# Batch 0 cut into three blocks, rankings spread to the end, one setup step moved

## The edit

Batch 0 is cut into three blocks, of tiles 0 to 3, 4 and 5, and 6 and 7; all other batches keep two. The jobs of its first two blocks come first, one block after the other; those of its third block are interleaved with batch 1's first block, as the second block's were before. That makes 17 blocks and 68 jobs in place of 16 and 64. The four-row setup on VectorE, which waits for all weights, leaves the end of the first tile's ranking and gets a planned time of 52 us. Rankings are planned 10.6 us apart up to tile 2, 16 us up to tile 11, and then evenly until shortly before the end of the gathers. In a job of two tiles, the row of maxima goes out in four transfers, one for each expert.

```diff
-    SPLIT = [[(0, 4), (4, 8)] for b in range(B)]
+    SPLIT = [[(0, 4), (4, 6), (6, 8)] if b == 0 else [(0, 4), (4, 8)] for b in range(B)]
+    HALVES = [(0, 4), (4, 8)]
...
-    JOBS = [(0, n) for n in range(NH)]
+    JOBS = [(f, n) for f in range(len(SPLIT[0]) - 1) for n in range(NH)]
     for b in range(B):
         for n in range(NH):
-            JOBS.append((2 * b + 1, n))
+            JOBS.append((last_block[b], n))
             if n < LAG and b > 0:
-                JOBS.append((2 * b, NH - LAG + n))
+                JOBS.append((first_block[b], NH - LAG + n))
             elif n >= LAG and b + 1 < B:
-                JOBS.append((2 * b + 2, n - LAG))
+                JOBS.append((first_block[b + 1], n - LAG))
...
-    rank_time = [max(8 + 10.6 * g, gathered(g - IDX + 1) + 8) for g in range(TILES)]
+    AHEAD, PACE = 11, 16.0
+    rank_time = [8 + 10.6 * min(g, 2) + PACE * max(0, min(g, AHEAD) - 2) for g in range(TILES)]
+    for g in range(AHEAD + 1, TILES):
+        rank_time[g] = rank_time[AHEAD] + (gathered(TILES - 3) - 8 - rank_time[AHEAD]) * (g - AHEAD) / (TILES - 1 - AHEAD)
+    at(52, "setup", 0)
     for g in range(TILES):
-        step = 1.15 if rank_time[g] == 8 + 10.6 * g else 3.2
+        step = 1.15 if g < 3 else 1.6 if g < AHEAD else 3.2
...
                 elif kind == "row_in":
...
+                    if nt == 4:
+                        sp.dma_start(q_st[k % 3][96:97, :, :].bitcast(F32).rearrange("a e (t c) -> a (e t) c", c=P),
+                                     mrow[:, :].bitcast(F32)).then_inc(row_in, 16)
+                    else:
+                        for e in range(NE):
+                            sp.dma_start(q_st[k % 3][96:97, e, 0:nt * P].bitcast(F32)
+                                         .rearrange("a (t c) -> a t c", c=P),
+                                         mrow[4 * e:4 * e + nt, :].bitcast(F32)).then_inc(row_in, 16)
...
+                if kind == "setup":
+                    setup()
...
-                        if k == 0:
-                            setup()
```

More of the change, by code:

```diff
@@ L26, in build @@
     NP = 8
-    SPLIT = [[(0, 4), (4, 8)] for b in range(B)]
+    SPLIT = [[(0, 4), (4, 6), (6, 8)] if b == 0 else [(0, 4), (4, 8)] for b in range(B)]
+    HALVES = [(0, 4), (4, 8)]
     BLOCKS = [(b, lo, hi) for b in range(B) for lo, hi in SPLIT[b]]
     NB = len(BLOCKS)
+    first_block = {b: min(f for f in range(NB) if BLOCKS[f][0] == b) for b in range(B)}
+    last_block = {b: max(f for f in range(NB) if BLOCKS[f][0] == b) for b in range(B)}
     LAG = 2
-    JOBS = [(0, n) for n in range(NH)]
+    JOBS = [(f, n) for f in range(len(SPLIT[0]) - 1) for n in range(NH)]
     for b in range(B):
         for n in range(NH):
-            JOBS.append((2 * b + 1, n))
+            JOBS.append((last_block[b], n))
             if n < LAG and b > 0:
-                JOBS.append((2 * b, NH - LAG + n))
+                JOBS.append((first_block[b], NH - LAG + n))
             elif n >= LAG and b + 1 < B:
-                JOBS.append((2 * b + 2, n - LAG))
+                JOBS.append((first_block[b + 1], n - LAG))
     NJ = len(JOBS)
     JOB = {block_head: j for j, block_head in enumerate(JOBS)}
-    first_block = {b: 2 * b for b in range(B)}
-    last_block = {b: 2 * b + 1 for b in range(B)}
     width = lambda f: P * (BLOCKS[f][2] - BLOCKS[f][1])
@@ L175, in build @@
     RES_BLOCKS = [f for f in range(NB) if BLOCKS[f][0] < NH]
-    for r, (lo, hi) in enumerate(SPLIT[0]):
-        last = max(ready[f] for f in RES_BLOCKS if BLOCKS[f][1] == lo)
+    for r, (lo, hi) in enumerate(HALVES):
+        last = max(ready[f] for f in RES_BLOCKS if lo <= BLOCKS[f][1] < hi)
         at(last + 5, "res", r)
@@ L320, in build @@
         sx_stored = [sem(f"sx_stored{i}") for i in range(2)]
-        res_in = [sem(f"res_in{i}") for i in range(len(SPLIT[0]))]
+        res_in = [sem(f"res_in{i}") for i in RES_BLOCKS]
         v_pe, v_act = sem("v_pe"), sem("v_act")
@@ L346, in build @@
         gate_at = lambda f, k: len(GATE) * f + GATE.index(k) + 1
+        row_at = [0]
+        for f, n in JOBS:
+            row_at.append(row_at[-1] + 16 * (1 if width(f) == 512 else NE))
         RANKED = 2 * ROUNDS
@@ L432, in _ @@
                         sp.dma_start(resid[q, lo * P:hi * P], sx[k % 2][q, 0:w])\
-                          .then_inc(res_in[k - first_block[b]], 16)
+                          .then_inc(res_in[k], 16)
                 elif kind == "q_store":
@@ L460, in _ @@
                     sp.wait_ge(row_act, k + 1)
-                    sp.dma_start(q_st[k % 3][96:97, :, 0:nt * P].bitcast(F32)
-                                 .rearrange("a e (t c) -> a (e t) c", c=P),
-                                 mrow[0:NE * nt, :].bitcast(F32)).then_inc(row_in, 16)
+                    if nt == 4:
[6 more added lines that the diff above has]
+                                         mrow[4 * e:4 * e + nt, :].bitcast(F32)).then_inc(row_in, 16)
                 elif kind == "rep_load":
@@ L612, in _ @@
                         if b < NH:
-                            act.wait_ge(res_in[k - 2 - first_block[b]], 16 * (b + 1))
+                            act.wait_ge(res_in[k - 2], 16)
                     act.activation(sx[k % 2][:, 0:w], ps[:, 0:w], ACT.Identity, bias=b_hl[:, :]).then_inc(sx_act, 1)
@@ L630, in _ @@
                 elif kind == "row_c":
-                    m = NE * width(JOBS[k][0]) // P
                     act.wait_ge(row_pe, k + 1)
-                    wait(act, row_in, 16 * k)
-                    act.activation(mrow[0:m, :], gbank("row_t", k)[0:m, 0:P], ACT.Copy)\
+                    wait(act, row_in, row_at[k])
+                    act.activation(mrow[:, :], gbank("row_t", k)[0:NE * 4, 0:P], ACT.Copy)\
                        .then_inc(row_act, 1)
@@ L675, in _ @@
                 elif kind == "res_c":
-                    lo, hi = SPLIT[0][k]
+                    lo, hi = HALVES[k]
                     act.wait_ge(res_pe, k + 1)
@@ L829, in _ @@
                 elif kind == "row_t":
-                    m = NE * width(JOBS[k][0]) // P
                     ps = opened("row_t", k)
                     pe.wait_ge(mx_dve, max_from[k + 1])
-                    pe.transpose(ps[0:m, 0:P], mx[k % 2][:, :, 0:m // NE].bitcast(F32), ident[:, :])\
+                    pe.transpose(ps[0:NE * 4, 0:P], mx[k % 2][:, :, :].bitcast(F32), ident[:, :])\
                       .then_inc(row_pe, 1)
@@ L840, in _ @@
                     if k == unit_from[group_from[j]]:
-                        pe.wait_ge(row_in, 16 * (j + 1))
+                        pe.wait_ge(row_in, row_at[j + 1])
                     ps = opened("score", k)
@@ L897, in _ @@
                 elif kind == "res":
-                    lo, hi = SPLIT[0][k]
+                    lo, hi = HALVES[k]
                     ps = opened(kind, k)
-                    pe.wait_ge(res_in[k], 16 * NH)
+                    for f in RES_BLOCKS:
+                        if lo <= BLOCKS[f][1] < hi:
+                            pe.wait_ge(res_in[f], 16)
                     mm(ps[:, 0:(hi - lo) * P], centre[:, :], resid[:, lo * P:hi * P], start=True, stop=True)\
@@ L969, in _ @@
             for kind, k, *more in ORDER:
-                if kind == "pre_stat":
+                if kind == "setup":
+                    setup()
+                elif kind == "pre_stat":
                     dve.wait_ge(x_in, 16 * (k + 1))
@@ L1120, in _ @@
                     dve.wait_ge(tail_in, 32 * (k + 1))
-                    for r, (r_lo, r_hi) in enumerate(SPLIT[0]):
+                    for r, (r_lo, r_hi) in enumerate(HALVES):
                         if r_lo < hi and lo < r_hi:
```

## What the kernel has to compute

```python
scores = jnp.where(A != 0, -jnp.arange(N), -jnp.inf)
vals, idx = jax.lax.top_k(scores, 25)                # first 25 neighbours of each row
agg = jnp.where(valid, X[idx], -jnp.inf).max(axis=2) # gathered rows, maximum (0 joins if degree <= 25)
x = x + relu(concat([X, agg]) @ W + b)               # X = layernorm(x)
...
q = einsum('bnsd,neod->bneso', sx, wq)               # 4 heads n, 4 experts e, D = 32
scores = einsum('bnesd,bntd->bnest', q, k) * d ** 0.5 + causal
qkv = einsum('bnest,bntd->bnesd', softmax(scores), v)
mixed = (qkv weighted by a softmax gate over e)
resid = sx[arange(nh), arange(nh)]                   # rows of batches 0 to 3, used by all batches
out = x + tail(layernorm(mixed + resid))             # two 32x32 layers, layernorm, gate over heads
```

## Where the time went without the edit

| | |
|---|---|
| median of three runs | 2729.31 us (2728.21 to 2733.56) |
| profiled execution: time, span | 2728.33 us, 2726.5 us |
| busy: TensorE, VectorE, ScalarE, GpSimd | 2003.3, 1873.8, 1680.6, 1616.6 us |
| chain that ended last, by engine | PE 41%, DVE 26%, ACT 14%, issue 9%, DMA 6% |
| 64 tiles of gathers (1600 indirect DMAs) | 1603.8 us busy, 762.9 us idle between them |
| granted TensorE clock, mean | 0.859 |

### Its profile

The page is one execution under the profiler, slowest core; times in us unless marked ns, Lnnn a source line. Parts: engine busy times, 40 slices in busy tenths (PEclk is TensorE's granted clock), DMA queues, the critical chain, the costliest instruction groups (busy, mean ns, idle before and its releaser), DMA issues.

```text
span 2726.5 us, 33920 instructions
## 1 busy us (share of the span) xinstructions
PE 2003.3 (73%) x10858; PEld 1022.5 (38%) x10858; DVE 1873.8 (69%) x2739; ACT 1680.6 (62%) x3928; POOL 1616.6 (59%) x1632
## 2 busy tenths in 40 slices
PE   0013857776788787878887788887888788878985
PEld 0002423333444444334443434443444444444432
DVE  6998868775878687867777677867656465645442
ACT  0003636664777667766686666766777577867873
POOL 6675577777776776666564766655776676700000
PEclk9999757986888878988898888987899788988987
DMA  4446564666666646565644656645566456622210
GB/s 94 90 101 147 123 134 103 131 118 133 132 133 134 127 112 141 119 142 127 126 103 105 141 125 127 131 102 109 110 128 132 90 113 126 120 72 65 67 33 19
DMA packets 203208, 305.80 MB, mean 112 GB/s; under 512 B 44596, under 2 KB 103416, under 8 KB 203032
## 3 DMA queue, kind: packets, MB, share of 16 engines
q0 software_dynamic: 51200, 104.96, 26.6%
q1 hardware_dynamic: 151832, 198.68, 25.9%
HBM read 239.48 MB, written 62.95 MB: 111 GB/s over the span
## 4 chain that ended last, share of the span: by engine, by line
PE 41%; DVE 26%; ACT 14%; issue 9%; DMA 6%; SPq 3%; ACTq 0%; DVEq 0%; POOL 0%; POOLq 0%
PE PVO L861 8%; PE MX L818 7%; DVE mx L1053 7%; ACT MX L652 7%; PE G L845 6%; DVE top L999 4%; DVE score L1001 4%; PE PVO L758 4%; ACT probs L641 3%; DVE fetched L1011 3%; PE G L803 2%; DMA k_st<-sx_cols 2%; PE MX L825 2%; PE G L848 1%; DVE score L985 1%
## 5 line engine op out<-in xcount | busy, mean ns | idle before, releaser
L541 POOL DMA_INDIRECT fetched<-table,index x1600 | 1603.8, 1002 | 762.9 <-issue 477.1
L1053 DVE TENSOR_REDUCE mx<-MX 128x1 fp32r<-128x896 f32 (+6 forms) x704 | 719.3, 1025 | 517.9 <-PE MX L825 514.6
L641 ACT ACTIVATE probs<-G 128x512 f32<-128x512 f32 (+1 forms) x1216 | 682.1, 578 | 458.6 <-PE G L845 271.3
L652 ACT ACTIVATE MX<-MX,mx 128x128 f32<-128x128 f32 (+7 forms) x1024 | 735.5, 722 | 202.3 <-DVE mx L1053 198.2
L818 PE MATMUL MX<-k_st,q_st 96*128 96x512 f32 (+3 forms) x1536 | 541.5, 440 | 206.7 <-ACT MX L652 157.6
L845 PE MATMUL G<-q_st,k_st 97*128 97x512 f32 (+3 forms) x1536 | 618.0, 452 | 50.9 <-ACT probs L641 13.2
L758 PE MATMUL PVO<-still 128*128 128x256 bf16 x1438 | 430.7, 299 | 32.1 <-DMA k_st<-sx_cols 32.1
L818 PEld LDWEIGHTS MX<-k_st,q_st 96*128 96x128 f32 x1536 | 289.7, 226 | 305.8 <-ACT MX L652 217.2
L861 PE MATMUL PVO<-probs,v_sb 128*32 128x512 f32 (+3 forms) x3072 | 383.6, 575 | 14.7 <-ACT probs L641 13.7
L845 PEld LDWEIGHTS G<-q_st,k_st 97*128 97x128 f32 x1536 | 301.6, 216 | 111.2 <-ACT probs L641 26.8
L999 DVE MAX8 top<-score 128x8 f32<-128x1024 f32 x256 | 312.6, 1221 | 2.8
(11 more groups left out here) (150 smaller groups left out, 1594.9 us busy)
## 6 DMA issues: line engine op xcount, KB each, us to landing
q_st<-q_cols SPq DMA_DIRECT2D x192, 256.0 KB
adj_t<-in_adj SPq DMA_DIRECT2D x64, 512.0 KB
q_cols<-q_hl SPq DMA_DIRECT2D x64, 512.0 KB
fetched<-table,index POOLq DMA_INDIRECT x1600
rep<-sx_cols SPq DMA_DIRECT2D x256, 64.0 KB
k_st<-sx_cols SPq DMA_DIRECT2D x192, 64.0 KB
sx_cols<-sx_hl SPq DMA_DIRECT2D x16, 512.0 KB, 3.9
xa<-in_x SPq DMA_DIRECT2D x8, 512.0 KB, 7.3
```

The costliest lines, as they stand in the source:

```text
L541: pool.indirect_dma_start(fetched[k % 2][:, r, :], None, table[k // T][:, :], bass.IndirectOffsetOnAxis(ap=index[:, k % IDX, r:r + 1], axi ...
L641: act.activation(probs[k % NP][:, 0:ne * w], gbank("score", k)[:, 0:ne * w], ACT.Exp)\
L652: last = act.activation(MX[k % 2][:, base:base + n_cols], MX[k % 2][:, base:base + n_cols], ACT.Exp, bias=mx[j % 2][:, e, t:t + 1].bitcast ...
L1053: dve.tensor_reduce(mx[j % 2][:, e0:e0 + ne, t], src, AX.X, ALU.max, negate=True).then_inc(mx_dve, 1)
```

## Measured

The kernel now needs 1.2% more time.

The change made the kernel slower: 2760.06 us (2745.02 to 2776.99, ten runs) against 2728.76 us (2711.35 to 2742.2, ten runs), a ratio of 1.0117 with a 95% interval of 1.0095 to 1.014. The profiled execution after took 2764.36 us with a span of 2762.2 us.

The account below looks back on a forecast made before the run. From about 400 us on, attention jobs streaming through TensorE, ScalarE and VectorE were taken to bound the kernel. A gain of 33 us less 8 us of costs gave 25 us less: 2704 us, range 2670 to 2732.

Parts of the forecast that it names:

- The late rankings: From about 400 us on: rankings spread over the late stretches should neither give nor cost much, TensorE's pace not depending on VectorE's load.
- The strongest way to the other side: From 2000 us on: late rankings delay maxima, aggregations, last gathers; early lead waited away at batch 1; 2750 us, slower 0.21.
- the head start: Batch 0: jobs of tiles 4 and 5, ready two gathered tiles earlier, start the stream sooner; taken as worth 33 us.
- The hole: Between batch 0's two blocks, about 340 to 386.45 us: filling it gains 20 to 46 us, taken as 33.
- less 8: Cost set against the gain: four more jobs, one more tail and four transfers, estimated at half an operand wait, 8 us.
- The relief of VectorE and GpSimd in the early stretch: Early: wider ranking pace and moved setup relieve GpSimd's 43.6 us and VectorE's 23.4 us, so most gain is kept.

## Review

### Why the prediction was wrong

**The late rankings were said to neither give nor cost; the last sixteen tiles took 46 us longer with them, and that is the main cause.** 25 us less were forecast, and 31 us more were measured. The change spread the rankings of neighbours, VectorE's work ahead of each gather, to the end of the gathers. The step that this costs little rested on two stretches of the kernel before in which TensorE was equally busy (164.65 and 165.08 of 200 us) while VectorE had 157.76 and 110.15 us. What the runs showed in its place, over equal work (from the end of one tile's aggregation to that of another):

| kernel | tiles 47 to 55: VectorE busy, time | tiles 55 to 63: VectorE busy, time | ratio to before |
|---|---|---|---|
| before | 175, 293.2 us | 156, 279.1 us | 1 |
| changed | 223, 315.3 us | 210, 302.8 us | 1.0117 |
| changed, late rankings cut to 32 of 1024 columns | 174, 294.6 us | 168, 286.9 us | 0.9965 |
| changed, rankings ending three tiles earlier | 230, 315.6 us | 185, 287.1 us | 0.9958 |

With the late rankings cut short and all else kept, the kernel took 2715.32 us in place of 2760.06, and 37 of the 46 us went. With the late plan undone and the third block kept, the two stretches took 577.7 us, as before (572.3); with the late plan in the old kernel, without a third block, they took 624.2 us. So the third block doesn't cost there. In the first stretch the loss is VectorE's load and not a late index: with the rankings ending three tiles earlier every late index was ready 95 us or more ahead of its gather, and the same 22 us were lost. The gathers waited there 10 us more for VectorE's aggregations and 11.5 us more for the stored table. In the second stretch they waited 19.6 us for two indices that the late rankings had not finished.

The trace of the kernel before could have told this, had the stretches been cut by work. Counted by gathered batches, it had two tails and eight rankings from tile 39 to 47, which took 308 us, and two tails and no ranking from tile 55 to 63, which took 279: 29 / 8 = 3.6 us for a ranking of some 10 us. That is a rough price, for the batch between, with one ranking, took 293 us. The pair of 200 us windows compared an earlier time with a later one, where rankings were not the only difference. The Trainium skill, "Perfetto Trace Analysis", section "Identifying the Most-Contended Engine", says that matmul busy time is not a good measure of how near a kernel is to its roofline. This trace agrees that it misleads, though it shows the clock and not the pipelining that the page gives as its reason: for the same eight tiles and the same 1357 weight loads TensorE was busy 244.66 us before and 255.12 us after, at granted clocks of 0.86 and 0.83 (means between its two levels, 2.4 and 1.2 GHz), so the busy share stayed above 80% while the time grew by 7.5%.

**The strongest way to the other side, put at 2750 us, was the right one.** It said that the late rankings would delay the chain and the last gathers and that the head start would be waited away at batch 1. The first happened. The second happened in part: 72 us of lead fell to 22 there, and these were kept up to batch 4. Its load was put too high, 48 us of VectorE in 200 us where 48 us in 315 were measured, and its price too low, a third of that time where 22 of 48 us were lost; but the path was the right one, and it got a chance of 0.21. Its 2750 us was not worked out: a third of 48 us in each of the two stretches from 2000 to 2400 us is 32 us, which gives 2761 us, and that this is so near the measured time is in part luck.

**The hole was put at 33 us less 8; filling it was worth nothing.** The hole is the time from 340 to 386 us in which TensorE had little to do between the first two blocks, and the third block was to fill it. It did close: TensorE had 43.4 us from 350 to 400 us in place of 24.7, and the second job of batch 1's first block was 72 us earlier. But the next jobs need all of batch 1, and its last tile came only 24 us earlier, so the lead fell to 22 us. From 500 to 600 us GpSimd gathers at nearly the same rate in both kernels, 76 and 77 us busy in 100. What TensorE did meanwhile, from the end of batch 1's gather to the first output of its second block, before and then after (length; busy time with instructions of PE, PEld, DVE, ACT, POOL; clock; DMA share; GB/s):

```profile
613.00:736.00 123.00, 90.91 (x449) 46.68 (x447) 91.49 (x129) 68.84 (x155) 90.67 (x91) 0.76 0.60 122
```

```profile
590.00:714.00 124.00, 77.32 (x317) 40.59 (x319) 81.84 (x108) 61.33 (x138) 95.48 (x94) 0.66 0.59 117
```

The stretch is as long with 317 matmuls as with 449: work that had been done earlier left a hole there. With the rankings ending three tiles earlier, two blocks took 0.9919 of the time before and three blocks 0.9958, with intervals that overlap. With the old ranking plan the three blocks alone made the kernel slower, 1.0063.

**The relief of VectorE and GpSimd in the early stretch was seen rightly, and it was the only gain that the runs showed.** GpSimd's wait for aggregations up to 420 us fell from 43.6 to 12.1 us. Batch 1 came 24 us earlier, and with a wider spread of the rankings alone, without a third block and with the setup in its old place, 31 us earlier. It was taken only as the condition for keeping the block's gain; it was the gain itself. What the moved setup gives by itself no run shows.

**What stays open.** How the cost splits between the spread itself and its nearness to the end is known only roughly. From tile 15 to 63 the profiles took:

| rankings after tile 15 | kernels | us |
|---|---|---|
| fifteen tiles ahead of the gather | before; late plan undone; three blocks alone | 1790 to 1793 |
| spread, ending three tiles earlier | three blocks; two blocks; three blocks with rankings 34 us apart | 1810 to 1817 |
| spread to the end, the late ones cut short | changed | 1817 |
| spread to the end | changed; late plan alone | 1850, 1859 |

So some 20 us go with the spread and some 40 with running it to the end. Within this the middle and the end trade places: with a planned pace of 34 to 35 us between rankings tiles 15 to 46 took 1190 to 1199 us, with the shorter paces 1169 to 1183. No cause of that was shown. Three kernels that are the same program up to tile 50 differed by up to 16 us in when one and the same tile was done, so one profile settles no difference of that size at a single tile.

### What to carry to other kernels

Judge whether an engine's load matters by the time that equal work takes, cut at the same milestones, with all else that runs in the stretch counted; equal busy shares of the main engine in two windows don't show it. Filling an early hole gains no more than the next input comes earlier, so look first for what that input waits for. Work that may run far ahead can be dear in the steady stream: here spreading it helped the crowded start, and ending it three tiles earlier brought back most of what it cost later. End it well before its consumer needs it.

### What the runs showed of the hardware

Gathers whose rows nearly all coincide are slow. With the late gathers on a few rows (by the code; addresses aren't in the trace), a packet of the gather took 679 ns on average from tile 50 on, against 220 ns for the earlier tiles of the same run; with rows scattered it was 218 and 221 ns. The kernel took 2984 us in place of 2715 us, though as many packets and bytes moved.

With VectorE's late load taken away, TensorE was also granted more: for the same matmuls and order, tiles 47 to 55 had a clock of 0.86 in place of 0.83, and TensorE was busy 245.7 us in place of 255.1, while the stretch gained 21 us. Whether the higher clock made the stretch shorter or came with it isn't shown. VectorE's load doesn't set the clock by itself: in the kernel with rankings planned 34 us apart and ending three tiles earlier, VectorE had 224.7 us there, the clock was 0.86 too, and the stretch took 306.9 us in place of 315.3.
